# One block for preparation, graph layers and expert 0's gate, with gather spans cut at single chunks

## The edit

`prepare` and `graph_layers` become one block, `graph`. The edge lists are loaded ahead of `x`, `x` comes tile by tile, and the first two relations' weights follow, then what `pe` needs. The counts are made beside the first 8 message products of layer 0: after each half product TensorE adds 5 chunks, two products of 313 and 312 columns each (before: 5 products of 8 columns per chunk, ahead of the messages). `pe` is computed in layer 0's sum stage. Spans count single chunks in turns of 9 (before: groups of 5 in turns of 10); the gathered rows share their buffers with the outgoing messages. Expert 0's gate products move into layer 1's sum stage, tile 0 after the sum of tile 2, tile 1 after that of tile 3, and the others behind the sum of tile 4. PSUM is primed with bf16 zeros of one row, and the payload presets stand behind the first key seeds. The sorts themselves stay.

```diff
-G = 5
-NGRP = NC // G
-NB = 2 * G
+NB = 9
+NCP = -(-NC // NB) * NB
+CU = 5
 HALF = D // 2
...
+        rows = sb("rows", [EC, 2 * NT, D])
+        y_out = [rows[:, j * NT:(j + 1) * NT, :] for j in range(2)]
+        idx_now = sb("idx_now", [EC, NB], I32)
+        hot = sb("hot", [EC, NB, TP])
...
+        pos_w = gate_w
+        pos_e, pos_b, counts = feat[0:NEXP, 0:D], feat[0:1, D:2 * D], feat[0:NREL, 2 * D:2 * D + TOK]
+        pe_rows = feat[0:NEXP, 3 * D:4 * D].rearrange("p (a b) -> p a b", a=2)
...
+        def chunk(first, turn, j):
+            return nc.s_assert_within(first + turn * NB, 0, NCP - NB,
+                                      skip_runtime_bounds_check_because="a span ends at the last chunk") + j
...
             for n, e in enumerate((src, etype, dst)):
                 sync.dma_start(edges_i[:, n, :], e.rearrange("(c p) -> c p", p=EC)).then_inc(edges_loaded, 16)
+            for t in range(NT):
+                sync.dma_start(x_tok[:, t, :], tiles(x)[:, t, :]).then_inc(x_loaded[t], 16)
+            for j in range(2):
+                load_relation(0, j)
...
+                if layer == 0:
+                    sync.wait_ge(chunk_done[0], NB + 3 * NB)
+                    for j in range(2):
+                        load_relation(1, j)
+                    sync.wait_ge(summed[0], NT)
+                    load_root(1)
+                    sync.wait_ge(logits, 1)
+                    load_gate()
...
+            def scale(t):
+                pool.wait_ge(feat_taken[2], t + 1)
+                if t >= 2:
+                    pool.wait_ge(gated, 2 * (t - 1))
+                pool.tensor_tensor(xs[:, t % 2, :, :], h_feat[:, :, t * TP:(t + 1) * TP],
+                                   pe_now[:, :].rearrange("p (k a) -> p k a", a=1).to_broadcast([P, KD, TP]),
+                                   ALU.mult).then_inc(xs_made, 1)
...
+                    if layer == 1 and t >= 2:
+                        if t == 2:
+                            pool.wait_ge(pe_now_set, 1)
+                        scale(t - 2)
+            scale(NT - 2)
+            scale(NT - 1)
...
+            def message(layer, turn, j, t, count_chunks=None):
+                n = j * NT + t
+                if t == 0:
+                    pe.wait_ge(w_loaded[layer][j], turn * 16 + 16)
+                if n == 4:
+                    pe.wait_ge(feat_taken[layer], NT)
+                pe.wait_ge((act_took, dve_took)[n % 2][layer], turn * NT + (n // 2 + 1))
+                for half in range(2):
+                    cols = slice(half * HALF, (half + 1) * HALF)
+                    for k in range(KD):
+                        last = pe.matmul(slots[2 + n % 2][0:TP, half, 0:HALF], h_feat[:, k, t * TP:(t + 1) * TP],
+                                         w_rel[j][:, k, cols], start=(k == 0), stop=(k == KD - 1))
+                    if half == 1:
+                        last.then_inc(product[layer], 1)
+                    if count_chunks is not None and n < COUNTING:
+                        count_chunks((2 * n + half) * CU)
+            def count_chunks(first):
+                for c in range(first, first + CU):
+                    pe.wait_ge(dst_hot, c + 1)
+                    for side, (token, tokens) in enumerate(TOK_HALVES):
+                        last = pe.matmul(slots[1][0:NREL, side, 0:tokens], hot_rel[:, c % CU, :],
+                                         hot_dst[:, c % CU, token:token + tokens], start=(c == 0), stop=(c == NC - 1))
+                    last.then_inc(dst_used, 1)
...
+            def gate(t, slot):
+                pe.wait_ge(xs_made, t + 1)
+                for half in range(2):
+                    cols = slice(half * HALF, (half + 1) * HALF)
+                    pe.matmul(slot[0:TP, half, 0:HALF], ones[0:1, 0:TP], gate_b[0:1, cols], start=True, stop=False)
+                    for k in range(KD):
+                        last = pe.matmul(slot[0:TP, half, 0:HALF], xs[:, t % 2, k, :], gate_w[:, k, cols],
+                                         start=False, stop=(k == KD - 1))
+                    last.then_inc(gated, 1)
...
+                if layer == 0:
+                    for n in range(2 * NT):
+                        message(0, 0, n // NT, n % NT, count_chunks)
+                        if n == COUNTING:
+                            pe.wait_ge(cinv_made, 1)
+                            for t in range(NT):
+                                last = pe.transpose(ps_cinv[:, t, :], counts[:, t * TP:(t + 1) * TP],
+                                                    ident[0:NREL, 0:NREL])
+                            last.then_inc(cinv_turned, 1)
+                with pe.Fori(1 if layer == 0 else 0, NREL // 2) as turn:
...
+                    if t >= 1:
+                        pe.wait_ge(taken if layer == 0 else normed[1], t)
+                        if layer == 0 and t == 1:
+                            turn_pos()
+                        turn_features(layer + 1, t - 1)
+                    if layer == 1 and t == 2:
+                        gate(0, slots[0])
+                    if t == 3:
+                        pe.wait_ge(feat_taken[layer + 1], 2)
+                        if layer == 1:
+                            pe.wait_ge(gate_taken, 2)
+                        if layer == 0:
+                            pos_logits()
                         root(layer, 4)
-                    if t >= 1:
-                        pe.wait_ge(taken[0] if layer == 0 else normed, t)
-                        turn_features(layer + 1, t - 1)
-                pe.wait_ge(taken[0] if layer == 0 else normed, NT)
+                        if layer == 1:
+                            gate(1, slots[1])
+                    if layer == 1 and t == 4:
+                        gate(2, slots[2])
+                pe.wait_ge(taken if layer == 0 else normed[1], NT)
                 turn_features(layer + 1, NT - 1)
+                if layer == 0:
+                    turn_pe()
+            pe.wait_ge(feat_taken[2], 4)
+            gate(3, slots[3])
+            pe.wait_ge(gate_taken, 4)
+            gate(4, slots[1])
...
+            def hot_chunks(first):
+                for c in range(first, first + CU):
+                    dve.wait_ge(dst_used, c + 1)
+                    dve.tensor_scalar(hot_dst[:, c % CU, :], iota_n[:, :], dst_f[:, c:c + 1], None, ALU.is_equal)
+                    dve.tensor_scalar(hot_rel[:, c % CU, :], iota_r[:, :], et_f[:, c:c + 1], None,
+                                      ALU.is_equal).then_inc(dst_hot, 1)
+            def invert_counts():
+                dve.wait_ge(dst_used, CU + NC)
+                for side, (token, tokens) in enumerate(TOK_HALVES):
+                    last = dve.tensor_scalar(counts[:, token:token + tokens], slots[1][0:NREL, side, 0:tokens], 1.0, None,
+                                             ALU.max)
+                link(last)
+                dve.reciprocal(counts[:, :], counts[:, :]).then_inc(cinv_made, 1)
...
+            edges()
+            make_spans()
+            for t in range(NT):
+                dve.wait_ge(x_loaded[t], 16)
+                normalise_tile(dve, link, x_tok[:, t, :], h_tok[:, t, :], stats[:, t, :, :], mean_var[:, t, :],
                                rstd[:, t:t + 1], LN_EPS1, std_asked, lambda: dve.wait_ge(std_ready, t + 1)
-                               ).then_inc(normed, 1)
+                               ).then_inc(normed[0], 1)
             for layer in range(len(gnn)):
-                take(dve, dve.tensor_copy, 1, layer, dve_took[layer])
+                dve.sem_inc(dve_took[layer], 1)
                 if layer == 0:
-                    dve.wait_ge(pool_link, 2 * (NC // GU))
+                    for n in range(2 * NT):
+                        if n < COUNTING:
+                            hot_chunks(2 * n * CU)
+                            hot_chunks((2 * n + 1) * CU)
+                        if n % 2 == 1:
+                            take(dve, dve.tensor_copy, 0, 0, n)
+                        if n == COUNTING - 1:
+                            invert_counts()
...
-                last = pe.matmul(mask_ps[0:TP, first:first + BANK], ident[0:TP, 0:TP], h_mixed[:, 0:BANK],
-                                 start=True, stop=True)
+                last = pe.matmul(mask_ps[0:TP, first:first + BANK], zeros[0:1, 0:TP], zeros[0:1, :], start=True, stop=True)
             last.then_inc(primed, 1)
-            pe.wait_ge(gate_loaded, 16 * (2 * BLK + 1))
             for half in range(2):
-                pe.matmul(slots[half], ident[0:TP, :], h_mixed[:, 0:BANK], start=True, stop=True)
+                pe.matmul(slots[half], zeros[0:1, 0:P], zeros[0:1, :], start=True, stop=True)
                 last = pe.matmul(slots[half][0:TP, 0:HALF], ones[0:1, 0:TP], gate_b[0:1, half * HALF:(half + 1) * HALF],
                                  start=True, stop=True)
             last.then_inc(slots_primed, 1)
-            pe.wait_ge(bias_ready, 2)
```

(189 more changed lines are left out.)

401 lines of the change are left out of this document (160 added, 241 removed).

## The program it belongs to

```python
TOK, D, NREL, EDGES, NEXP, KTOP = 625, 768, 8, 10000, 16, 384      # D = features

def rgcn(x, src, dst, etype, W, root, b):          # edges come sorted by dst
    seg = dst * 8 + etype
    sums = segment_sum(x[src], seg); cnt = segment_sum(1, seg)
    mean = (sums / maximum(cnt, 1)[:, None]).reshape(TOK, 8, D)
    return einsum('nri,rio->no', mean, W) + x @ root + b

h = relu(rgcn(layernorm(x), ..., W1, root1, b1))
x = x + rgcn(h, ..., W2, root2, b2)
hs = layernorm(x)
pe = softmax(posembed @ pos_w + pos_b)             # 16 x 768
y = shared_mlp(hs)
for i in range(16):
    gate = (hs * pe[i]) @ gate_w + gate_b
    weight, idx = top_k(gate, 384)                 # per token, of 768
    y += mlp_i(take_along_axis(hs, idx) * softmax(weight))
x = x + silu((layernorm(y) * ln_g + ln_b) @ m1_w + m1_b) @ m2_w + m2_b
```

## Baseline

| | us |
|---|---|
| median of 3 runs | 6616.82 |
| lowest, highest | 6612.23, 6621.87 |
| profiled execution, its own time | 6609.57 |
| span in its trace | 6607.8 |

### Its profile

How to read it: one execution, slowest core, us unless ns; L and a number is a source line. 1 busy time by engine, 2 the same in 40 slices (tenths; PEclk the granted TensorE clock), 3 DMA queues, 4 the chain that set the end, 5 groups by cost and what they waited for, 6 DMA issues and landing times. The chain is left out here.

```text
span 6607.8 us, 71535 instructions
## 1 busy us (share of the span) xinstructions
PE 5715.4 (86%) x16753; PEld 3046.0 (46%) x16753; DVE 5167.9 (78%) x6645; ACT 2654.3 (40%) x4413; POOL 4157.6 (63%) x3692
## 2 busy tenths in 40 slices
PE   7998998889888888888888888888888888889988
PEld 5554554445444444444444444444444444445554
DVE  3012003599999999999999999999999999998841
ACT  0000000344554545454545454545454555544431
POOL 2324016467776777777777777777777777767740
PEclk9999999999999999999999999999999999999999
DMA  3348238000000000000000000000000000001001
GB/s 88 112 128 212 104 110 215 17 22 15 15 15 15 15 15 15 15 15 15 15 15 15 15 15 29 0 29 0 29 15 15 15 15 15 15 29 36 26 25 52
DMA packets 118130, 260.56 MB, mean 39 GB/s; under 512 B 39264, under 2 KB 50022, under 8 KB 117782
## 3 DMA queue, kind: packets, MB, share of 16 engines
q1 hardware_dynamic: 70422, 180.18, 7.8%
q0 software_dynamic: 47360, 77.17, 4.8%
HBM read 222.43 MB, written 34.58 MB: 39 GB/s over the span
## 5 line engine op out<-in xcount | busy, mean ns | idle before, releaser
L1261 PE MATMUL mask_ps<-key,neg_ident 125*125 125x480 f32 (+7 forms) x4128 | 1878.3, 573 | 583.3 <-DVE key L1658 577.1
L1363 POOL TENSOR_TENSOR pay<-pay_side,pay 125x480 int32<-125x480 int32 (+9 forms) x1120 | 1306.1, 1166 | 643.8 <-DVE pay L1681 636.9
L1543 ACT COPY mask_ps<-key 125x960 f32<-125x960 f32 (+7 forms) x1152 | 954.6, 829 | 1704.7 <-DVE pay L1698 1028.1
L1355 POOL TENSOR_TENSOR pay_side<-pay 125x480 int32<-125x480 int32 (+9 forms) x1120 | 1301.1, 1162 | 341.3 <-DVE pay L1698 161.3
L1261 PEld LDWEIGHTS mask_ps<-key,neg_ident 125*125 125x125 f32 x4128 | 730.0, 191 | 1473.6 <-DVE key L1658 1012.4
L1681 DVE COPY_PREDICATED pay<-mask_ps,pay 125x960 f32<-125x960 int32 (+6 forms) x1120 | 1240.1, 1107 | 58.0 <-POOL pay_side L1355 26.2
L1648 DVE TENSOR_TENSOR key<-mask_ps,key 125x960 f32<-125x960 f32 (+6 forms) x1120 | 1091.5, 975 | 58.9 <-PE mask_ps L1261 36.4
L1658 DVE TENSOR_TENSOR key<-mask_ps,key 125x960 f32<-125x960 f32 (+6 forms) x1120 | 1092.2, 975 | 0.0
L1261 PE MATMUL mask_ps<-key_top,neg_ident 125*125 125x480 f32 (+3 forms) x1472 | 603.1, 538 | 142.0 <-DVE key_top L1658 131.6
L1196 PE MATMUL slot_ps<-gate_w,xs 128*125 128x384 f32 x1920 | 679.4, 491 | 0.0
L1208 PE MATMUL slot_ps<-w_exp,hid 128*125 128x384 f32 x1920 | 671.6, 488 | 8.4 <-issue 8.4
(11 more groups left out here) (187 smaller groups left out, 5757.8 us busy)
## 6 DMA issues: line engine op xcount, KB each, us to landing
w_rel<-L_gnn_W SPq DMA_DIRECT2D x16, 2304.0 KB, 23.2
w_exp<-L_ffn_ed_w SPq DMA_DIRECT2D x16, 2304.0 KB, 8.4
messages_dram<-y_out_g SPq DMA_DIRECT2D x12, 1875.0 KB
w_exp<-L_ffn_eg_w SPq DMA_DIRECT2D x16, 1152.0 KB, 5.4
w_exp<-L_ffn_eu_w SPq DMA_DIRECT2D x16, 1152.0 KB, 7.9
messages_dram<-y_out_g SPq DMA_DIRECT2D x20, 375.0 KB
root_w<-L_gnn_root SPq DMA_DIRECT2D x2, 2304.0 KB
w_exp<-L_ffn_sg_w SPq DMA_DIRECT2D x4, 1152.0 KB, 5.8
```

Source lines behind the costliest of these rows:

```text
L1261: last = pe.matmul(mask, neg_ident[0:TP, 0:TP], operand, start=False, stop=True, skip_group_check=True)
L1355: pool.tensor_tensor(shares(pay_was(turn, u), turn, u)[1].bitcast(I32), first, second, ALU.add).then_inc(pays_added, 1)
L1363: pool.tensor_tensor(second, shares(pay_was(turn, u), turn, u)[1].bitcast(I32), first, ALU.subtract).then_inc(pays_taken, 1)
L1543: act.copy(seed_of(turn, u), compared(turn, u)[0]).then_inc(seeded, 1)
```

## A guess before measuring

The prediction took the start of VectorE's first key operation, 1220.20 us, as what counts, the sorts behind it only shifting. Start with counting -54, sums -21 and end -38 made -113, from 6616.8 to 6504 us, range 6480 to 6535.

## Timing with the edit

Change in run time: -1.3%.

The changed kernel takes 6529.01 us (median of 4 runs, 6527.94 to 6530.33) against 6614.52 us for the kernel before in the same comparison (median of 4, 6606.37 to 6621.87). The ratio is 0.9872 with a 95% interval of 0.9859 to 0.9884, so about 85 us less. Forecast were 6504 us, that is 113 us less: inside the range, but with a gain a third too large.

The account below looks back on a forecast made before the run.

Parts of the forecast that it names:

- The early start: Start of the kernel: with edges first and x by tiles, the first message product near 34 us, 76 us less.
- Counting between the messages: Layer 0, beside 16 half products: VectorE's chunks hidden, TensorE's ten extra products not; 22 us back, net -54 with the start.
- The ten extra products: TensorE's counting products for five chunks after each half product in layer 0: not hidden, an estimated 1.4 us together.
- The shorter spans: Sum stages: two turns of 9 hold a tile, 90 gathers a layer in place of 100; 15 us less a layer, -30.
- The price of the work moved into the sum stages: Sum stages: nine buffers cover about 13 us; the late root product with pe products or a gate tile exceeds that, +9.
- The end: Last bias product to first key operation, 77 us: about 39 left for transposes, gate tiles 2 to 4, priming, seed; -38.

## Review

### Where the prediction was right, and the step that made its sum too large

The main cause of the measured 85 us lies at the two ends of the graph layers. The first message product starts 78.6 us earlier (31.39 instead of 110.00), of which the counts, now between the first message products, take back 29.8. And from layer 1's last sum to the first key operation of the sorts 38.0 us pass instead of 75.0. Together that is 85.8 us; the two sum stages give 1.4 more, and 5.6 are lost from the first key operation on, which leaves the 81.6 us by which the profiled spans differ.

**The early start was right.** Forecast was a first message near 34 us, 76 us earlier; it came at 31.39. Before, counting started at 31.46, and 47.1 us of counting, 16.7 of inverting the counts and computing `pe` (the position weights of the experts), and 14.8 of normalising and transposing `x` stood ahead of the first message. The counts and `pe` now run beside later work, and `x` is normalised tile by tile while it is being loaded. The edge lists land at 3.37 instead of 24.62 us when they are loaded ahead of `x`, and VectorE works on them while `x` is still being loaded. What the order of the loads is worth by itself no run shows.

**Counting between the messages was right, and under-sized.** Forecast were 22 us in place of 47; measured are 26.2 (5.51 instead of 3.87 us, 16 times), 2.7 for a first half product of 6.80 us (others take 4.13), and 0.7 for the transposes. The ten extra products were estimated at 1.4 us together, from no row that was named; they take 1.44 us from their start to the next half product's (38.12 to 39.56); the other 0.2 us are the half product itself, which takes 4.07 us to the next start instead of 3.87. With all 80 chunks counted ahead of the messages the kernel took 6544.9 us, 16 more, the first message came at 75.92, and the one-hot tiles set the pace at 0.59 us a chunk: beside the message products they are hidden.

**The shorter spans were right in size.** 15 us a layer were forecast for 90 gathers in place of 100, and 90 it was: no tile took a third turn, 360 records of four to a chunk in layer 1. With expert 0's gate tiles all behind the sums, layer 1's sum stage took 152.9 us against 168.3 before the change, 15.4 less. With turns of ten chunks and all else as changed, the kernel took 6566.8 us, 38 more: the spans are worth no less than forecast. The forecast counted them as GpSimd's time; of the 15.4 us TensorE's own work gives 12.5 and its waits 2.9.

**The price of the work moved into the sum stages is the step that failed.** The prediction let nine buffers cover about 13 us of other TensorE work and charged 9 us for the overflow. Moved in are some 10 us of `pe` products in layer 0 and 20.6 us of gate tiles (expert 0's gate product of one token tile each) in layer 1. Gate tiles 0 and 1 cost layer 1's stage 17.6 of their 20.6 us, shown by moving them behind it (152.9 instead of 170.5 us, and the kernel took 6528.3 us, no different from 6529.0). In another profile, in which the program of this stage was the same and only the counts stood elsewhere, it took 166.9 us; measured from there the two tiles cost 14.0. For layer 0 only the trace speaks: its stage fell by 3.6 us, where 12.9 us of products fewer and 10.7 us more for `pe` would make 2.2. But this stage, with the same program, took 177.9 to 185.5 us in other profiles, so neither number is settled; no run took the `pe` products out.

Why work in the stage is hardly hidden: buffers cover work only where TensorE would have waited. Layer 1's sum stage, taken apart into TensorE's waits (the idle times before its rows) and the rest, which is its work:

| kernel | stage | waits | work |
|---|---|---|---|
| before the change | 168.3 | 14.5 | 153.8 |
| changed | 170.5 | 8.6 | 161.9 |
| all gate tiles behind the sums | 152.9 | 11.6 | 141.3 |
| turns of ten chunks | 191.7 | 12.0 | 179.7 |
| half of each chunk's products left out | 171.7 | 35.9 | 135.8 |
| eighteen buffers | 173.8 | 11.1 | 162.7 |

Before the change TensorE waited only 14.5 us in the whole stage, and two gate tiles are 20.6 us of work; adding them took the waits from 11.6 to 8.6, so 3.0 us were hidden. Why not more was hidden, the trace shows in part: TensorE frees no buffer while it does other work, so that the gathers stop as well, 11.0 us behind gate tile 0 and 15.5 us behind the root product with gate tile 1. The nine gathered chunks that wait are summed at once afterwards, but the next nine are only then requested, at 1.51 us each. The tile after gate tile 0 took 25.1 us from its first product to its bias (1023.34 to 1048.48), of which its 18 chunks are 23.4 (18 x 1.30): the stage was paced by TensorE and by the gathers at nearly the same rate, and a gate tile delays both. This was tested from both sides. With half of every chunk's products left out the stage took 171.7 us: what TensorE had less of work it had more of waits, as the gathers set the pace (a granted clock of 0.71 in part of it made its products longer, too). With eighteen buffers it took 173.8 us, the transfers being slower early in the stage, and TensorE without a wait in its last 45 us. Only taking the gate tiles away, which relieves both, shortened it. How far TensorE's 162 us would be a floor by themselves stays open, since no run relieved the gathers without slowing their transfers.

**The end was right.** 38 us were forecast and 37.0 measured; in three other profiles in which this stretch has the changed kernel's program it took 34.9 us instead of 38.0, at a granted clock of 0.98 or 0.99 instead of 0.90. But it is not gate tiles 0 and 1 that gained it: with all five tiles behind the sums this stretch took 54.5 us against 75.0, so 20.6 us come from what stood around them. Before the change priming and transposes kept the first gate product until 1165.78, 22 us after the last bias product; with all five tiles behind the sums it starts 2.4 us after it. The other 16.4 are what the sum stage paid for.

**Not forecast:** the part from the first key operation to the end grew by 5.6 us. In all six profiles of kernels with the new block this part lies between 5389.9 and 5396.4 us against 5387.6 in the one profile of the kernel before. At VectorE's seventh operation for the larger key 0.4 us of the 5.6 is there and at the nineteenth 1.6, in the first sort, beside whose first units the payload presets now stand; the cause of the rest was not looked for. With one profile before the change, and executions of that kernel 15 us apart, it is not shown that the change caused it.

### What to carry to other kernels

When work moves beside a stage of gather and sum, first add up the waits of the engine that is to do it: no more than these can be hidden, and here 3.0 of 20.6 us were, with 11.6 us of waits. Then ask what the gathers do in the meantime: if buffers are freed only by the consumer, a burst on it stops the gathers too. Cutting the number of gathered pieces gained 15 us here, and counting beside the first products instead of ahead of them 16; moving large products from behind the stage into it was worth nothing. When a run that leaves work out of one engine does not get faster, look at that engine's waits and clock before you clear it.

### What was not expected of the hardware

- Halving a stage's products on TensorE left its busy time nearly as it was: 72 records in 39.24 us at a granted clock of 0.71, against 130 in 44.50 us at 1.00.
- With eighteen gathers allowed in flight instead of nine, the second nine into other buffers, the DMA engines' share rose from 0.97 to 1.05 in the same window (950 to 1000 us) and their rate fell from 237 to 211 GB/s; the median gather landed after 22 to 27 us instead of 8.8.
